# A four-layer graph network: the node stages of layers 1 and 2 written out

## The chip, the cores and the metric

The kernel runs on one core of a Trainium2 chip. The time is the device time of one execution in microseconds; of several executions the median is shown. All five engines of the core work from their own queues: TensorE (PE in the profile), VectorE (DVE), ScalarE (ACT), GpSimd (POOL) and SyncE (SP), which only starts transfers here. They wait for each other by semaphores that the program names.

## The reference

2048 nodes with 512 features, 32768 edges sorted by destination, four layers. Each layer ends in a layer norm of the node rows, and the network's state `x` is the sum of a layer's result and what went in. Cut to what the change touches:

```
layer 1:  msg  = relu(x[src] + edge_attr_64 @ W_e + b_e);  h = (1 + eps) * x + segment_sum(msg, dst)
          h    = silu(batch_norm(h @ W1 + b1));  h = silu(batch_norm(h @ W2 + b2))
          x    = layernorm(x + h)
layer 2:  s0, s1 = up-projections of x (W_up0, W_up1), gathered by src
          products of s0, s1 with an MLP of edge_attr_8 and with edge_attr_4, summed by dst: 8 x 128 features
          x    = layernorm(x + out-projection (W_out0, W_out1) / 10)
layer 3:  h    = x @ W_self.T + (mean over src of x) @ W_neigh.T + bias;  layernorm, gamma, beta
          x    = layernorm(x + h)
```

## The kernel before

All node rows stay in SBUF as `x_res`, 16 tiles of 128 nodes by 512 features. A layer has an edge stage and a node stage. An edge stage goes over 288 slot tiles of 128 edges (18 turns of 16): GpSimd starts an indirect DMA per tile that gathers 128 rows of the table in memory (`gather`, L485, into the eight buffers `gath`), TensorE multiplies by a one-hot matrix, and VectorE adds each pair of tiles into `acc`. The gather of tile T + 8 waits until tile T is used.

A node stage goes over the 16 node tiles. The order on each engine is written out by hand; `turns` (L60) runs a body as first turn, hardware loop, last turn, two nodes in a body.

Layer 1's node stage, after the second product has left h transposed in `hT`: (1) ScalarE applies silu in 128x128 pieces, 64 of them, into `gath2`/`gath3` (`act1`, L799); TensorE transposes four pieces back (`back1`, L1188); VectorE adds them to `x_res` and takes the statistics (`back1`, L1641). (2) When all 16 nodes are through, 16 `bn_aggr` (L1653), one square root (L812), one reciprocal (L1656). (3) VectorE normalises each row twice (`norm1`, L1658): into `gath4`/`gath5` for TensorE and into `x_res`. TensorE transposes (`uturn`, L1199), ScalarE copies out (`keep1`, L821), TensorE projects (`up1`, L1216), ScalarE copies out (L832), SyncE stores into the table (`up`, L409). GpSimd meanwhile clears all of `acc` in one memset (L517). Behind the stage stand two halves of layer 2's edge MLP (L1231 and L866), and then layer 2's edges.

Layer 2's node stage: ScalarE copies a node's 8x128 sums from `acc` to `dn` (`copy2`, L882), TensorE transposes the eight blocks (`turn2n`, L1273), ScalarE copies out (L899), TensorE projects (`nodes2`, L1289), VectorE adds to `x_res` into `dz` (L1746, L1747), takes statistics (L1518, L1521) and normalises (L1526, L1533). SyncE stores the row into layer 3's table (`nodes3`, L437). GpSimd clears `seen` (L522) after the first copy and the first half of `acc` (L524) after the sixteenth. After all products, SyncE loads layer 3's weights (2 MB) and bias, gamma and beta (256 KB each) over `wbuf` (L446 to L448). VectorE waits for all of them (`s_dense`, L1765) before its first one-hot of layer 3.

## Time and profile before

| | us |
|---|---|
| three runs | 2744.77, 2743.88, 2740.82 |
| median | 2743.88 |
| the profiled execution | 2740.82 |
| its span, first to last instruction | 2738.9 |
| layer 1's node stage and what follows it up to layer 2's first edge product | 1448 to 1525 |
| layer 2's edges | 1525 to 2202 |
| layer 2's node stage | 2202 to 2259 |
| from its end to layer 3's first edge product | 2259 to 2278 |
| layer 3's edges | 2278 to 2651 |

Busy shares of the span: PE 87%, PEld 52%, DVE 76%, ACT 48%, POOL 53%. The mean granted TensorE clock is 0.961 of full speed. PEld is the weight load of TensorE; an entry in square brackets at the end of a timeline row is the idle time of the engine ahead of the row and what ended it. "issue" is time in which the engine waited for nothing that the profile shows.

### The profile page before, as it was taken

To read this page: it belongs to the slowest core of one execution; us is meant where nothing else is said; L and a number is where in the kernel's file an instruction comes from. 1 tells how busy PE (TensorE), PEld (TensorE's weight loads), DVE (VectorE), ACT (ScalarE), POOL (GpSimd) and SP (SyncE) were. 2 spreads that over 40 slices of the span, in tenths; PEclk is the share of its full clock that TensorE was granted. 3 is DMA by queue.
4 is the path that set the end of the run, shared out by engine and by line. 5 is a ranking of instruction groups with operands and counts; after the bars stand their busy time and mean duration, and the time that the engine had idled before them with its cause. 6 is when DMAs were issued, how large, how long until landed. Compare 5 with 4: busy or idle time off the path is not lost.

```text
span 2738.9 us, 49593 instructions
## 1 busy us (share of the span) xinstructions
PE 2394.9 (87%) x9340; PEld 1422.9 (52%) x9340; DVE 2075.4 (76%) x5557; ACT 1303.6 (48%) x3440; POOL 1456.3 (53%) x1443
## 2 busy tenths in 40 slices
PE   1977729999949999989997899999999986999987
PEld 0566614444426666644445577777777772333333
DVE  7599928888789999952116799999999974666648
ACT  1588823333256566542317566666666660011005
POOL 4777777777667666620002444444444316777742
PEclk9999969999979999999997899999999998999999
DMA  8422258888857777740001544444454416777761
GB/s 313 116 60 64 61 160 287 287 290 290 251 183 220 219 217 217 211 79 0 0 0 69 154 140 140 140 142 135 142 144 135 126 57 212 207 203 207 207 114 62
DMA packets 222539, 428.78 MB, mean 157 GB/s; under 512 B 100368, under 2 KB 102032, under 8 KB 222352
## 3 DMA queue, kind: packets, MB, share of 16 engines
q0 software_dynamic: 99072, 308.37, 39.8%
q1 hardware_dynamic: 117184, 109.56, 12.3%
q10 hardware_dynamic: 6224, 10.20, 1.1%
q8 instruction: 21, 0.34, 0.1%
q14 instruction: 38, 0.31, 0.0%
HBM read 363.65 MB, written 62.13 MB: 155 GB/s over the span
## 4 chain that ended last, share of the span: by engine, by line
PE 59%; DVE 8%; DMA 7%; issue 5%; ACT 2%; POOL 2%; DVEq 2%; SPq 0%; POOLq 0%; ACTq 0%
PE bank L1263 9%; PE bank L1083 8%; PE bank L1265 7%; PE bank L1089 6%; DMA gath<-nodes,idx 5%; PE bank L1182 4%; PE bank L1169 4%; PE bank L1150 4%; PE bank L1247 3%; PE bank L1248 2%; PE bank L1267 2%; PE bank L1060 2%; DVE msg L1583 2%; PE bank L1325 2%; PE bank L1124 1%
## 5 line engine op out<-in xcount | busy, mean ns | idle before, releaser
L495 POOL DMA_INDIRECT gath<-nodes,idx x864 | 851.1, 985 | 668.1 <-issue 225.4
L862 ACT ACTIVATE scaled<-wbuf,slot 128x128 f32<-128x128 f32 x1152 | 364.2, 387 | 2.0 <-DVE wbuf L1683 1.7
L1089 PE MATMUL bank<-gath,wbuf 128*128 128x512 f32 x576 | 294.4, 618 | 52.1 <-DVE wbuf L1482 26.4
L482 POOL DMA_INDIRECT slots_by_dst<-stage_d,drow x256 | 273.9, 1070 | 115.8 <-issue 78.6
L1265 PEld LDWEIGHTS bank<-prod,scaled 128*128 128x128 f32 x1728 | 238.1, 191 | 138.8 <-issue 138.8
L495 POOL DMA_INDIRECT gath<-projected,idx x272 | 260.1, 956 | 85.3 <-issue 57.3
L1263 PE MATMUL bank<-prod,scaled 128*128 128x512 f32 x576 | 294.6, 593 | 0.0
L1083 PE MATMUL bank<-gath,small 128*128 128x512 f32 x544 | 261.8, 600 | 11.1 <-DVE small L1479 5.2
L1499 DVE TENSOR_TENSOR acc<-acc,bank 128x512 f32 x272 | 186.9, 687 | 95.0 <-PE bank L1083 81.2
L1265 PE MATMUL bank<-prod,scaled 128*128 128x128 f32 x1728 | 239.5, 275 | 0.0
L1150 PE MATMUL bank<-msg,oh 128*128 128x512 f32 x432 | 220.5, 592 | 0.5 <-ACT msg L711 0.5
L1040 PE MATMUL bank<-of_tile,of_lane 128*128 128x272 f32 x1024 | 169.3, 307 | 56.0 <-ACT of_lane L610 55.1
L858 ACT ACTIVATE dot<-gath,slot 128x128 f32<-128x128 f32 x288 | 115.3, 400 | 211.0 <-DVE prod L1705 198.1
L1089 PEld LDWEIGHTS bank<-gath,wbuf 128*128 128x128 f32 x576 | 96.3, 190 | 220.1 <-issue 191.7
L711 ACT ACTIVATE msg<-msg 128x512 f32<-128x512 f32 x216 | 136.3, 631 | 149.0 <-DVE msg L1583 149.0
L1583 DVE TENSOR_TENSOR msg<-bank,gath 128x512 f32<-128x512 f32 x288 | 197.2, 685 | 9.8 <-PE bank L1125 4.7
L1124 PE MATMUL bank<-we_hi,rowT 128*128 128x512 f32 x288 | 196.3, 681 | 8.9 <-DVE msg L1583 7.2
L1730 DVE TENSOR_TENSOR acc<-acc,bank 128x512 f32 x288 | 186.0, 694 | 2.2 <-PE bank L1267 2.1
L1040 PEld LDWEIGHTS bank<-of_tile,of_lane 128*128 128x128 f32 x1024 | 140.6, 188 | 85.4 <-DVE of_lane L1436 56.9
L1083 PEld LDWEIGHTS bank<-gath,small 128*128 128x128 f32 x544 | 96.3, 191 | 128.3 <-issue 91.9
L1508 DVE TENSOR_TENSOR seen<-seen,wbuf 128x256 f32 x144 | 61.6, 428 | 133.0 <-PE bank L1089 130.3
L1702 DVE TENSOR_TENSOR prod<-bank,gath 128x384 f32<-128x384 f32 x288 | 162.1, 563 | 0.0
(243 smaller groups left out, 4777.6 us busy)
## 6 DMA issues: line engine op xcount, KB each, us to landing
acc<-slots_by_dst SPq DMA_DIRECT2D x70, 320.0 KB, 4.7
last_parts<-hidden SPq DMA_DIRECT2D x36, 512.0 KB, 4.5
gath<-nodes,idx POOLq DMA_INDIRECT x864, 3.7
slots_by_dst<-pad_d SPq DMA_DIRECT2D x1, 11520.0 KB, 35.5
hidden<-last_hi SPq DMA_DIRECT2D x72, 128.0 KB
hidden<-last_lo SPq DMA_DIRECT2D x72, 128.0 KB
stage_d<-in_edge_attr SPq DMA_DIRECT2D x32, 256.0 KB
nodes<-gath SPq DMA_DIRECT2D x32, 256.0 KB, 2.0
```

The costliest lines, as they stand in the source:

```text
L482: pool.indirect_dma_start(slots_d, bass.IndirectOffsetOnAxis(ap=drow[:, h, k:k + 1], axis=0), stage_d[:, h, k, :], None).then_inc(sem(f"s_ ...
L495: pool.indirect_dma_start(gath[k][:, :], None, source, bass.IndirectOffsetOnAxis(ap=idx[:, h, k:k + 1], axis=0))\
L862: nc.scalar.activation(scaled[j % 4][:, m, :], oh2[:, k, :], ACT.Copy, scale=y[:, m:m + 1])\
L1040: ins = nc.tensor.matmul(bank[value][:, 0:ST0], of_lane[j % 4][:, value, :], of_tile[j % 4][:, :], start=isinstance(i, int) and i == 0 and ...
L1083: nc.tensor.matmul(bank[j % 4][:, :], oh[:, k, :], gath[k][:, :], start=True, stop=True)\
L1089: nc.tensor.matmul(bank[j // 2 % 4][:, :], oh[:, k, :], gath[k][:, :], start=j % 2 == 0, stop=j % 2 == 1)\
L1124: nc.tensor.matmul(bank[j % 4][:, :], rows, we_hi[:, :], start=True, stop=False)
L1150: nc.tensor.matmul(bank[4 + j // 2 % 2][:, :], oh1[:, j % H8, :], msg[j % 4][:, :], start=j % 2 == 0, stop=j % 2 == 1).then_inc(sem("L1_se ...
L1263: nc.tensor.matmul(bank[b][:, :], o[:, 0, :], q[:, 1:5, :], start=first, stop=last)
L1265: nc.tensor.matmul(bank[2 + b][:, P * m:P * m + P], o[:, 1 + m, :], q[:, 0, :], start=first and m == 0, stop=False, skip_group_check=True)
L1499: v.tensor_tensor(at, at, bank[j % 4][:, :], ALU.add).then_inc(sem("L0_acc"), 1)
L1583: v.tensor_tensor(msg[j % 4][:, :], bank[j % 4][:, :], gath[k][:, :], ALU.add).then_inc(sem("L1_add"), 1)
```

## The change

Layer 1's and 2's node stages lose their loops on ScalarE, TensorE and SyncE (layer 1 also on VectorE). Layer 1: silu in 16 pieces of 128x512, in place in `hT`; the transposes read `hT`; the norm's square root and reciprocal are taken for four nodes at a time; GpSimd normalises `x_res` in place, one row per node, and TensorE reads that; the second half of `acc` is cleared in 16 pieces between the nodes; the three parts of the stage run interleaved (`back1(n)`, `uturn(n - 5)`, `up1(n - 6)`). Layer 2: no copy to `dn`, the transposes read `acc`; the first half of `acc` is cleared once TensorE has transposed eight nodes. Layer 3's W_self, bias and beta are loaded at the start of layer 2's edges, W_neigh and gamma in layer 3 after 64 tiles.

```diff
-        w3 = wbuf[:, 0:4096].rearrange("p (k n) -> p k n", k=8)
-        bias3, gamma3, beta3 = (wbuf[:, 4096 + D * k:4096 + D * (k + 1)] for k in range(3))
+        w_self = wbuf[:, 2048:4096].rearrange("p (k n) -> p k n", k=4)
+        w_neigh = wbuf[:, 0:2048].rearrange("p (k n) -> p k n", k=4)
+        bias3, gamma3, beta3 = wbuf[:, 5120:5632], wbuf[:, 4096:4608], wbuf[:, 6656:7168]
...
+            for n in range(NT):
+                sp.wait_ge(sem("L1_ub"), n + 1)
+                sp.dma_start(table[1][n * P:n * P + P, :], gath[n % 2][:, :]).then_inc(sem(f"L1_st{n % 2}"), 16)
...
             sp.wait_ge(sem("mlp_st"), 64 * HALVES)
+            load(w_self, a["w3"].rearrange("(k p) n -> p k n", p=P)[:, 0:4, :], "s_dense")
+            load(bias3, a["bias"], "s_dense")
+            load(beta3, a["beta"], "s_dense")
             with sp.Fori(1, TURNS - 1) as i:
                 stack2(i)
             stack2(TURNS - 1)
...
-            sp.wait_ge(sem("L2_mm"), NT)
-            load(w3, a["w3"].rearrange("(k p) n -> p k n", p=P), "s_dense")
-            for k, name in enumerate(("bias", "gamma", "beta")):
-                load((bias3, gamma3, beta3)[k], a[name], "s_dense")
+            for n in range(NT):
+                sp.wait_ge(sem("x_norm"), 2 * NT + n + 1)
+                sp.dma_start(table[2][n * P:n * P + P, :], x_res[:, n, :]).then_inc(sem("L2_st"), 16)
+            sp.wait_ge(sem("L3_seg"), 4 * U)
+            load(w_neigh, a["w3"].rearrange("(k p) n -> p k n", p=P)[:, 4:8, :], "s_dense")
+            load(gamma3, a["gamma"], "s_dense")
...
             pool.wait_ge(sem("L1_h2"), 16)
             pool.memset(wbuf[:, 0:768], 0.0).then_inc(sem("s_wz"), 1)
-            pool.memset(acc[:, :], 0.0).then_inc(sem("s_az"), 1)
+            pool.memset(acc[:, 0:NT * D], 0.0).then_inc(sem("s_az"), 1)
+            for n in range(NT):
+                pool.wait_ge(sem("L1_rs"), n + 1)
+                pool.tensor_scalar(x_res[:, n, :], x_res[:, n, :], nmv[:, n, 0:1], nstd[:, n:n + 1], ALU.subtract, ALU.mult)\
+                    .then_inc(sem("x_norm"), 1)
+                pool.memset(own[:, n, :], 0.0).then_inc(sem("s_az"), 1)
             pool.wait_ge(sem("L1_st0"), 16 * (NT // 2))
             gather(2, table[1], "L1_st1", 16 * (NT // 2), "prod")
-            pool.wait_ge(sem("L2_hs"), 1)
+            pool.wait_ge(sem("L2_acc"), NG)
             pool.memset(seen[:, :, :].bitcast(F32), 0.0).then_inc(sem("s_az"), 1)
-            pool.wait_ge(sem("L2_hs"), NT)
+            pool.wait_ge(sem("L2_ntr"), NT // 2)
             pool.memset(acc[:, 0:NT * D], 0.0).then_inc(sem("s_az"), 1)
             gather(3, table[2], "L2_st", 16 * NT, "seg")
+            pool.wait_ge(sem("s_dense"), 16 * 8)
             for n in range(NT):
                 pool.wait_ge(sem("L3_t"), n + 1)
...
+            def silu2(piece):
+                c, g = divmod(piece, 4)
+                at = hT[:, g, c * 512:c * 512 + 512]
+                nc.scalar.activation(at, at, ACT.Silu, bias=bshift[:, g:g + 1], scale=bscale[:, g:g + 1]).then_inc(sem("L1_sT"), 1)
+            def root1(c):
+                act.wait_ge(sem("L1_mv"), 4 * c + 4)
+                nc.scalar.activation(nstd[:, 4 * c:4 * c + 4], nmv[:, 4 * c:4 * c + 4, 1], ACT.Sqrt, bias=eps_ln[:, :])\
+                    .then_inc(sem("L1_std"), 1)
+            def keep1(n):
                 act.wait_ge(sem("L1_utr"), n + 1)
                 wait(act, sem("L1_umm"), n - 1)
+                nc.scalar.activation(gath[6 + n % 2][:, :], bank[2 + n % 2][:, :], ACT.Copy).then_inc(sem("L1_uT"), 1)
...
+            for piece in range(16):
+                silu2(piece)
+            for n in range(4, NT + 6):
+                if n % 4 == 0 and n <= NT:
+                    root1(n // 4 - 1)
+                if 5 <= n < NT + 5:
+                    keep1(n - 5)
+                if n >= 6:
+                    up1(n - 6)
...
+            turned2n(0)
+            turned2n(1)
+            for n in range(NT):
+                if n + 2 < NT:
+                    turned2n(n + 2)
+                root(2, n, n % 2)
...
+            def back1(n):
+                pe.wait_ge(sem("L1_sT"), 4 * (n // 4) + 4)
+                wait(pe, sem("L1_z"), n - 1)
+                for g in range(4):
+                    ins = nc.tensor.transpose(bank[n % 2][:, P * g:P * g + P], hT[:, g, n * P:n * P + P], ident[:, :])
...
+                pe.wait_ge(sem("x_norm"), NT + n + 1)
                 wait(pe, sem("L1_uT"), n - 1)
-                nc.tensor.transpose(bank[2 + s][:, 0:P], gath[4 + s][:, 0:P], ident[:, :])
+                nc.tensor.transpose(bank[2 + s][:, 0:P], x_res[:, n, 0:P], ident[:, :])
...
+            for n in range(NT + 6):
+                if n < NT:
+                    back1(n)
+                if 5 <= n < NT + 5:
+                    uturn(n - 5)
+                if n >= 6:
+                    up1(n - 6)
...
-                pe.wait_ge(sem("L2_hs"), n + 1)
+            def turn2n(n):
+                s = n % 2
                 wait(pe, sem("L2_nT"), (n - 1) * 2)
                 for k in range(8):
-                    ins = nc.tensor.transpose(bank[2 * s + k // 4][:, P * (k % 4):P * (k % 4) + P], dn[s][:, k, :], ident[:, :])
+                    at = n * 2 * D + P * k
+                    ins = nc.tensor.transpose(bank[2 * s + k // 4][:, P * (k % 4):P * (k % 4) + P], acc[:, at:at + P], ident[:, :])
...
-                        pe.wait_ge(sem("s_dense"), 16 * 7)
+                        pe.wait_ge(sem("s_dense"), 16 * 6)
                         pe.wait_ge(sem("L3_xT"), n + 1)
                         wait(pe, sem("L3_kept"), n * 2)
-                    ins = nc.tensor.matmul(bank[7][:, :], dnT[0][:, k, :], w3[:, k, :], start=k == 0, stop=k == 3)
+                    ins = nc.tensor.matmul(bank[7][:, :], dnT[0][:, k, :], w_self[:, k, :], start=k == 0, stop=k == 3)
...
+            pe.wait_ge(sem("s_dense"), 16 * 8)
...
+            def inverse1(c):
+                dve.wait_ge(sem("L1_std"), c + 1)
+                v.reciprocal(nstd[:, 4 * c:4 * c + 4], nstd[:, 4 * c:4 * c + 4]).then_inc(sem("L1_rs"), 4)
+            for n in range(NT):
+                dve.wait_ge(sem("L1_btr"), n + 1)
+                v.tensor_tensor(x_res[:, n, :], x_res[:, n, :], bank[n % 2][:, :], ALU.add).then_inc(sem("L1_z"), 1)
+                dve.wait_ge(sem("L1_z"), n + 1)
+                step(v.bn_stats(nst[:, n, :], x_res[:, n, :]))
+                v.bn_aggr(nmv[:, n, :], nst[:, n, :]).then_inc(sem("L1_mv"), 1)
+                if n % 4 == 0 and n > 0:
+                    inverse1(n // 4 - 1)
+            inverse1(NT // 4 - 1)
+            dve.wait_ge(sem("s_az"), 1 + NT)
             dve.wait_ge(sem("x_norm"), 2 * NT)
             def onehot2(i, jj):
...
+            dve.wait_ge(sem("s_az"), 3 + NT)
+            dve.wait_ge(sem("s_dense"), 16 * 6)
```

## Rows read from the trace of the kernel before

**Rows 1.** The page, part 4: shares by engine of the chain that ended last.
```profile
PE 59%; DVE 8%; DMA 7%; issue 5%; ACT 2%; POOL 2%; DVEq 2%; SPq 0%; POOLq 0%; ACTq 0%
```

**Rows 2.** Windows: stretch, length, engines busy (us, x), TensorE clock, DMA share, GB/s.
```profile
1478.00:1484.00 6.00, 6.00 (x30) 5.63 (x31) 4.43 (x9) 2.39 (x4) 0.00 (x0) 0.54 0.12 45
1484.00:1500.00 16.00, 16.00 (x137) 15.66 (x137) 12.03 (x23) 11.96 (x22) 0.00 (x0) 1.00 0.44 165
```

**Rows 3.** Timeline of ScalarE, layer 1's node stage: start, us, what [idle before].
```profile
1447.99 24.73 ACT L805 ACTIVATE gath<-hT,bshift,bscale 128x128 f32<-128x128 f32 x64
1472.74 1.28 ACT L812 ACT_TABLE_LOAD   x1
...
1504.52 0.60 ACT L832 ACTIVATE gath<-bank 128x512 f32<-128x512 f32 x1 [0.95 <-DMA nodes<-gath]
```

**Rows 4.** Timeline of ScalarE: the wide silu of the first batch norm.
```profile
1330.57 11.38 ACT L781 ACTIVATE acc<-acc,bshift,bscale 128x512 f32<-128x512 f32 x16
```

**Rows 5.** Timeline of VectorE, layer 1: two additions, the averages, the reciprocal.
```profile
1450.84 0.69 DVE L1646 TENSOR_TENSOR x_res<-x_res,bank 128x512 f32<-128x512 f32 x1 [3.36 <-PE bank L1194]
...
1452.38 0.69 DVE L1646 TENSOR_TENSOR x_res<-x_res,bank 128x512 f32<-128x512 f32 x1
...
1475.38 1.17 DVE L1653 BATCH_NORM_AGGREGATE nmv<-nst 128x2 f32<-128x6 f32 x16
1476.92 0.25 DVE L1656 RECIPROCAL nstd<-nstd 128x16 f32<-128x16 f32 x1 [0.37 <-ACT nstd L812]
```

**Rows 6.** Timeline of TensorE: back-transposes; later one node of transposes and projection.
```profile
1449.69 1.11 PE L1194 MATMUL bank<-ident,gath 128*128 128x128 f32 x4 [5.46 <-ACT gath L805]
...
1483.84 0.27 PE L1206 MATMUL bank<-ident,gath 128*128 128x128 f32 x1
...
1484.29 1.06 PE L1223 MATMUL bank<-wup,gath 128*128 128x128 f32 x8
1485.18 0.27 PE L1206 MATMUL bank<-ident,gath 128*128 128x128 f32 x1
```

**Rows 7.** Groups by line: GpSimd's two-input products of layer 3's last stage.
```profile
L530 POOL TENSOR_TENSOR gath<-gath,wbuf 128x512 f32<-128x512 f32 x16 | 20.4, 1272 | 72.8 <-ACT gath L961 72.8
```

**Rows 8.** Timeline of GpSimd: layer 1's clear, layer 2's second clear.
```profile
1444.97 13.76 POOL L517 MEMSET acc<- 128x16384 f32 x1
...
2242.82 6.92 POOL L524 MEMSET acc<- 128x8192 f32 x1 [35.53 <-ACT dn L889]
```

**Rows 9.** Timelines and a window, head of layer 2's node stage: ScalarE, TensorE.
```profile
2202.66 2.00 ACT L889 ACTIVATE dn<-acc 128x1024 f32<-128x1024 f32 x2 [6.54 <-DVE acc L1730]
...
2203.86 3.54 PE L1282 MATMUL bank<-ident,dn 128*128 128x128 f32 x16 [2.82 <-ACT dn L889]
...
2222.33 1.04 PE L1282 MATMUL bank<-ident,dn 128*128 128x128 f32 x8
...
2203.00:2207.00 4.00, 3.14 (x15) 3.17 (x16) 0.00 (x0) 2.83 (x5) 3.23 (x1) 0.59 0.00 0
```

**Rows 10.** Timeline of VectorE, layer 2's node stage: two of the normalisations.
```profile
2224.97 0.55 DVE L1533 TENSOR_SCALAR x_res<-wbuf,mv,rstd 128x512 f32 x1
...
2244.41 5.61 DVE L1533 TENSOR_SCALAR x_res<-wbuf,mv,rstd 128x512 f32 x1
```

**Rows 11.** Timeline, into layer 3's edges: VectorE, then GpSimd's gathers.
```profile
2277.45 0.87 DVE L1482 TENSOR_SCALAR wbuf<-iota,slot 128x128 f32<-128x128 f32 x4 [18.73 <-DMA wbuf<-in_beta]
...
2261.72 0.95 POOL L495 DMA_INDIRECT gath<-nodes,idx  x1 [11.98 <-DMA nodes<-x_res]
2262.97 0.94 POOL L495 DMA_INDIRECT gath<-nodes,idx  x1 [0.30 <-issue]
...
2280.70 0.94 POOL L495 DMA_INDIRECT gath<-nodes,idx  x1 [9.27 <-PE bank L1089]
```

**Rows 12.** Groups by line, GpSimd, 2280 to 2640 us.
```profile
L495 POOL DMA_INDIRECT gath<-nodes,idx x280 | 272.1, 972 | 95.7 <-issue 50.3 <-PE bank L1089 44.8 <-ACT idx L925 0.6
```

**Rows 13.** The chain in order of time, layer 3's last gather: start, us, what.
```profile
2638.26 11.32 DMA gath<-nodes,idx
```

More of the change, by code:

```diff
@@ L797, in _ @@
             act.wait_ge(sem("L1_bn"), 2)
-            def act1(i):
-                for s in range(2):
-                    n = i * 2 + s
-                    wait(act, sem("L1_btr"), n - 1)
-                    for g in range(4):
-                        ins = nc.scalar.activation(gath[2 + s][:, P * g:P * g + P], hT[:, g, bass.ds(n * P, P)], ACT.Silu,
-                                                   bias=bshift[:, g:g + 1], scale=bscale[:, g:g + 1])
-                    ins.then_inc(sem("L1_sT"), 1)
@@ L825, in up1 @@
-            def up1(i):
-                for s in range(2):
-                    n = i * 2 + s
-                    keep1(i, s + 1)
-                    act.wait_ge(sem("L1_umm"), n + 1)
-                    wait(act, sem(f"L1_st{s}"), i * 16)
-                    nc.scalar.activation(gath[s][:, :], bank[4 + s][:, :], ACT.Copy, scale=P ** -0.5).then_inc(sem("L1_ub"), 1)
-            turns(act, NT // 2, up1)
+                nc.scalar.activation(gath[6 + n % 2][:, :], bank[2 + n % 2][:, :], ACT.Copy).then_inc(sem("L1_uT"), 1)
@@ new lines, in up1 @@
+            def up1(n):
+                act.wait_ge(sem("L1_umm"), n + 1)
+                wait(act, sem(f"L1_st{n % 2}"), n // 2 * 16)
+                nc.scalar.activation(gath[n % 2][:, :], bank[4 + n % 2][:, :], ACT.Copy, scale=P ** -0.5).then_inc(sem("L1_ub"), 1)
+            for piece in range(16):
[7 more added lines that the diff above has]
+                    up1(n - 6)
@@ L899, in turned2n @@
                     nc.scalar.activation(dnT[s][:, 4 * b:4 * b + 4, :], bank[2 * s + b][:, :], ACT.Copy).then_inc(sem("L2_nT"), 1)
-            copy2(0, 0)
-            copy2(0, 1)
-            turned2n(0, 0)
-            copy2(0, 2)
-            turned2n(0, 1)
-            def nodes2(i):
-                for s in range(2):
-                    n = i * 2 + s
-                    copy2(i, s + 3)
-                    turned2n(i, s + 2)
-                    root(2, n, s)
-            turns(act, NT // 2, nodes2, last=2)
+            turned2n(0)
[4 more added lines that the diff above has]
+                root(2, n, n % 2)
             def idx3(i, hh):
@@ L1186, in _ @@
             turns(pe, 4, second1)
-            def back1(i):
-                for s in range(2):
-                    n = i * 2 + s
-                    pe.wait_ge(sem("L1_sT"), n + 1)
-                    wait(pe, sem("L1_z"), n - 1)
-                    for g in range(4):
-                        ins = nc.tensor.transpose(bank[s][:, P * g:P * g + P], gath[2 + s][:, P * g:P * g + P], ident[:, :])
-                    ins.then_inc(sem("L1_btr"), 1)
-            turns(pe, NT // 2, back1)
-            def uturn(i, ss):
-                at_n = ahead(i, ss, 2, NT // 2)
-                if at_n is None:
-                    return
-                _, s, n = at_n
-                pe.wait_ge(sem("L1_xn"), n + 1)
+            def back1(n):
[3 more added lines that the diff above has]
+                    ins = nc.tensor.transpose(bank[n % 2][:, P * g:P * g + P], hT[:, g, n * P:n * P + P], ident[:, :])
+                ins.then_inc(sem("L1_btr"), 1)
@@ L1210, in uturn, with up1 @@
                 ins.then_inc(sem("L1_utr"), 1)
+            def up1(n):
+                s = n % 2
+                pe.wait_ge(sem("L1_uT"), n + 1)
+                wait(pe, sem("L1_ub"), n - 1)
+                for m in range(4):
+                    ins = nc.tensor.matmul(bank[4 + s][:, P * m:P * m + P], gath[6 + s][:, P * m:P * m + P],
+                                           wup[:, min(m, 1), :], start=True, stop=True)
+                ins.then_inc(sem("L1_umm"), 1)
             pe.wait_ge(sem("s_wup"), 32)
@@ L1213, in _ @@
             pe.wait_ge(sem("L1_ev2"), 16)
-            uturn(0, 0)
-            def up1(i):
-                for s in range(2):
-                    n = i * 2 + s
-                    uturn(i, s + 1)
-                    pe.wait_ge(sem("L1_uT"), n + 1)
-                    wait(pe, sem("L1_ub"), n - 1)
-                    for m in range(4):
-                        ins = nc.tensor.matmul(bank[4 + s][:, P * m:P * m + P], gath[6 + s][:, P * m:P * m + P],
-                                               wup[:, min(m, 1), :], start=True, stop=True)
-                    ins.then_inc(sem("L1_umm"), 1)
@@ L1351, in _ @@
                 for k in range(4, 8):
[L1352 removed]
+                    ins = nc.tensor.matmul(bank[4 + s][:, :], dnT[s][:, k, :], w_neigh[:, k - 4, :], start=k == 4, stop=k == 7)
                 ins.then_inc(sem("L3_mm"), 1)
```

103 lines of the change are left out of this document (17 added, 86 removed).

## The prediction

> **What bounds the kernel now.** I read the page's chain of waits first: TensorE holds 59% of it, VectorE 8%, transfers 7% [rows 1]. Those are the edge stages, and the change leaves their instructions alone. So I went on to the three places that it does touch, by timelines of single engines. The reader is to see this in them.
>
> Layer 1's node stage. ScalarE works without a gap on 64 narrow silus for 24.73 us, and a table load follows [rows 3]; only then come the square root and the reciprocal [rows 5], and only then the second half of the stage, which ends with ScalarE's last copy at 1505.1 [rows 3]. What stands behind it (layer 2's edge MLP) begins on ScalarE and TensorE when they are through, so a shift of that end goes on one for one.
>
> Layer 2's node stage. TensorE idles until ScalarE's first copy is made [rows 9]; after that VectorE sets the pace, one node in (2244.41 - 2224.97) / 7 = 2.78 us. One of its normalisations takes 5.61 us instead of 0.55 [rows 10]: it ends when GpSimd's clear of 6.92 us ends [rows 8].
>
> Into layer 3. VectorE stands 18.73 us for the transfer of beta. GpSimd issued eight gathers from 2261.72 on and then idled until 2280.70, because no buffer came free [rows 11]. From there to 2640 it issues 280 gathers in 272.1 + 95.7 us, one in 1.31 us, and of its idle time next to nothing is more than the 0.30 us between two issues [rows 11, 12]: layer 3's edges run at GpSimd's pace.
>
> **The change, part by part.** *Silu.* 16 wide pieces take 11.38 us where they were traced [rows 4], 0.71 each. Four must be through before the first transpose: 1448.0 + 2.8 = 1450.8, 1.1 us later than now. All are through at 1459.4, with the table load (1.28) at 1460.7.
>
> *Statistics.* VectorE spends 1.54 us from one addition to the next [rows 5], and now also one average: 1.17 / 16 = 0.07, with its wait about 0.1, so 1.65 in all. The first addition comes at 1450.8 + 1.2 (four transposes, low clock, rows 6) = 1452.0. Four nodes are through at 1458.6, so the root waits for ScalarE: 1460.7 + 0.3, and the reciprocal 0.25, make 1461.3.
>
> *GpSimd's normalisation* is not in the trace: one input of 512 elements. Its ends are a clear of 512 elements, 6.92 / 16 = 0.43 and some overhead, 0.52 [rows 8], and the product with two inputs, 1.27 [rows 7]. I take the middle, 0.9, since neither is nearer. A node then costs GpSimd 0.9 + 0.52 + 0.1 = 1.5 us. Where the Trainium skill says (GPSIMD Engine Reference, 4.1 Engine selection) that operations of one input run at roughly line rate there, the row would cost about what the clear does; the stage would end 1.5 us earlier than below.
>
> *The interleaved rounds.* The first normalised row stands at 1461.3 + 0.9 = 1462.2. From here TensorE does a back-transpose, a transpose and a projection in each round: 0.45 + 0.45 + 0.89 at the full clock [rows 6], with hand-offs 1.9 us, against GpSimd's 1.5 and VectorE's 1.65. So TensorE is the bound, and it starts at its lower level: in the kernel before it was busy throughout 1478 to 1484 at 0.54 of full speed and had 1.00 after that [rows 2]. Six such microseconds do the work of three: 2.8 us lost. Ten rounds end at 1462.2 + 19.0 + 2.8 = 1484.0. At the nodes 8 and 12 TensorE waits for the new group (root, reciprocal, first row), about 1 us each: 1486.0. VectorE's last node: 1487.5; root, reciprocal and hand-offs: 1488.3. GpSimd's last four rows, 4 x 1.42 - 0.52 + hand-offs = 5.3: 1493.6. The last row's transpose 0.45, copy 0.6 [rows 3], projection 0.89, copy 0.6 and four hand-offs of 0.2: 1496.9. Against 1505.1 that is **8.2 us** less; with 0.52 or 1.27 for the row, 9.7 or 6.7.
>
> Queued behind the new waits: GpSimd's gathers of layer 2 stand behind sixteen rows and clears, but need the last store anyway, later than those. TensorE's back-transposes stand behind uturn's wait for GpSimd, and VectorE waits for them: that is the price of the group waits above. The pieces of the clear lie between the rows; only the last of 0.52 is beside work. The first half of the clear takes 6.9 us from 1445 and is over long before GpSimd's first row. SyncE's unrolled stores have the same waits: nothing.
>
> VectorE's additions read `x_res` beside GpSimd's reads of it, which no row of before shows. If each held the other up by a whole row, a node would cost VectorE 1.65 + 0.9 = 2.55 for the eleven nodes left, 28 us from 1460.3, and the stage would end at 1498.3: 1.4 us worse. The Trainium skill (SBUF, Who interferes with whom) says that VectorE with at most one SBUF input outside its two-port modes does not contend; the additions take their other input from PSUM. By that, nothing.
>
> *Layer 2's head.* Without the copy TensorE can start at 2202.7 instead of 2203.86 [rows 9]: 1.15 us. Its 16 transposes took 3.54 us at 0.59 of the clock, after an idle stretch of 2.8 us [rows 9]; now the idle is 1.6. If the clock holds, 1.8 more are gained; I don't count on it. ScalarE's other fifteen copies (2.00 for two, rows 9) lay beside VectorE: nothing.
>
> *The moved clear.* It is released after the eighth node's transposes: the row at 2222.33 is that one, so 2223.4 on the old scale, to 2230.3. VectorE's normalisation at 2224.97 [rows 10] would then wait 5.35 us, where one waits 5.61 - 0.55 = 5.06 now: 0.3 worse. Anywhere within a node of 2.78 the wait is 4.1 to 6.9, so between 1.0 better and 1.9 worse. The clear of `seen` still ends before VectorE's first node. The one long row fits an exclusive hold of the port. The Trainium skill (SBUF, Who interferes with whom) has VectorE's `tensor_scalar` in a two-port mode and GpSimd lock each other out for a whole instruction; it speaks against a gain from clearing earlier. If the lock were not the cause, the stall could vanish (rival 5).
>
> *Layer 3's start.* W_self, bias and beta (1.5 MB) now go out early in layer 2, ahead of the next load of the MLP's rows on SyncE's queue. All 2.75 MB of them landed within 18.7 us [rows 11]; those rows are needed some 35 us after the stage's start (16 tiles), so nothing. If that cover failed it would cost TensorE the excess once, a few microseconds. VectorE's one-hots are then ready at 2259; the ninth gather goes out behind the eighth, 2261.72 + 8 x 1.25 = 2271.7, instead of 2280.70: **9.0 us**, and the stage keeps GpSimd's pace, so it arrives. TensorE could gain 12 at its first tile, but waits for gathers then. W_neigh and gamma (1.25 MB) pass during layer 3's edges: 0 to 1 us. Behind them on SyncE are only the outputs.
>
> **Sum.** 8.2 + 1.15 - 0.3 + 9.0 = 18.1 us. The profiled execution took 2740.82 (span 2738.9), so it would take 2722.7; it was the fastest of the three. On their median, 2743.88, the forecast is **2725.8**. Bounds: layer 1 gives 6.7 to 9.7, layer 2 -0.75 to 3.95 (0.85 taken, with -1.6 or +1.3 for the stall, +1.8 for the clock), layer 3 8 to 9; the forecast's own range is 2721 to 2730.
>
> **Rivals.** (1) GpSimd's row is dearer than its two-input product, say 2.0 us. Its round is 2.6: 1461.3 + 16 x 2.6 - 0.5 + 3.3 = 1505.7, and layer 1 gains nothing: 2743.88 - 9.85 + 0.6 = 2734.6. For it: no row shows the instruction. Against: one input less than at 1.27. (2) TensorE stays at its lower level in the rounds: 10 x 3.6 and then six of 2.7, ending at 1462.2 + 36 + 16.2 + 1.5 = 1516: 11 us later, 2745. Against: TensorE is busy all through, as when it rose [rows 2]. (3) The other side: GpSimd's row at 3.2 us. Round 3.8, end 1524.9, 19.8 later: 2743.88 - 9.85 + 19.8 = 2753.8. Zero is at 2.56 us for the row, a measurable loss from 2.9. (4) Layer 3 gives its head start back: its last gather took 11.32 us to land [rows 13], so transfers bound the end, and if they did so for long, the 9.0 are gone: 2734.8. Against: that latency is the exception, and the gathers in the tail start earlier too. (5) The clear hits nothing: 5.35 us more gained, 2720.4. Against: VectorE has a normalisation every 2.78 us and the clear lasts 6.92.
>
> **Chances.** Forecast 0.67, (1) 0.12, (2) 0.04, (3) 0.04, (4) 0.07, (5) 0.06. A measurement here tells no change from about 0.2%, 5.5 us. Faster: 0.67 + 0.12 + 0.07 + 0.06 = 0.92; within: 0.04; slower: 0.04. The range takes in rivals 1, 4 and 5: 2718 to 2736.
>
> **What would show it.** After: ScalarE's silu row near 11.4 us; GpSimd's normalisation row near 0.9; TensorE's granted clock 1.00 from about 1470 on; the last copy of layer 1 near 1497; one VectorE normalisation of 5 to 7 us in layer 2's node stage, now near its fifth node; no gap over 1.5 us between GpSimd's eighth and ninth gathers of layer 3. Wrong would be: a GpSimd row over 1.3, TensorE at 0.5 after 1475, or a gap that reappears further down in layer 3.

## The result, and the profile after

| | before | after |
|---|---|---|
| median (14 runs each) | 2741.29 us (2737.67 to 2745.91) | 2735.68 us (2729.60 to 2739.20) |
| the profiled execution | 2740.82 us | 2737.06 us |
| its span | 2738.9 us | 2735.3 us |

The ratio is 0.9977, with a 95% interval of 0.9968 to 0.9985: 5.6 us less, where 18.1 less was forecast. A later batch with the same kernel gave 2734.00 against 2740.17 (0.9980, 0.9971 to 0.9989). So the change is a gain that can just be measured, and a third of what was expected.

The table below divides the span at the same events in the trace of before and in two traces of the changed kernel. "Last add" is VectorE's last addition into `acc` in layer 2; layer 2's first edge product is VectorE's first one.

| us | before | after | after, again |
|---|---|---|---|
| start to layer 1's first silu | 1447.99 | 1451.16 | 1448.75 |
| first silu to last copy of layer 1 | 57.13 | 59.08 | 59.85 |
| from there to layer 2's first edge product | 21.29 | 20.77 | 19.05 |
| to the last add | 676.21 | 676.66 | 676.12 |
| to layer 3's first gather | 59.10 | 56.69 | 56.66 |
| first to ninth gather | 18.98 | 10.11 | 10.17 |
| ninth to 288th gather | 357.56 | 362.70 | 361.60 |
| to the end | 100.64 | 98.13 | 101.00 |

The first and last rows differ between the two traces of one kernel (by 2.4 and 2.9 us) about as much as from before: these are differences from one execution to the next. Of the rest, layer 1 was to give 8.2 us and costs 2 to 2.7; layer 2's node stage gives 2.4; the ninth gather comes 8.8 earlier in its stage, as forecast; and 4 to 5 us of that are gone again at the 288th.

*Layer 1.* The timelines of ScalarE and GpSimd in the changed kernel answer to [rows 3, 8] (start us, us, engine, line, operation; in brackets the idle time before and what ended it):

```profile
1451.16 11.39 ACT L800 ACTIVATE hT<-hT,bshift,bscale 128x512 f32<-128x512 f32 x16
1462.56 1.28 ACT L804 ACT_TABLE_LOAD   x1
1463.86 0.30 ACT L804 ACTIVATE nstd<-nmv,eps_ln 128x4 f32<-128x4 f32 x1
...
1509.64 0.60 ACT L815 ACTIVATE gath<-bank 128x512 f32<-128x512 f32 x1 [0.35 <-PE bank L1181]
```

```profile
1502.43 2.08 POOL L512 TENSOR_SCALAR x_res<-x_res,nmv,nstd 128x512 f32<-128x512 f32 x1
1504.45 0.53 POOL L514 MEMSET acc<- 128x512 f32 x1
1504.95 2.08 POOL L512 TENSOR_SCALAR x_res<-x_res,nmv,nstd 128x512 f32<-128x512 f32 x1
```

Silu takes 11.39 us instead of 24.73. But a normalised row costs GpSimd 2.08 us, and with its piece of the clear a new row comes every 2.53 us (1502.43 to 1504.95). TensorE waits for it in each round, as its timeline shows; the chain of waits (second fence: start, us, what; only its longest pieces) says the same for the second half of the stage:

```profile
1499.52 0.33 PE L1170 MATMUL bank<-ident,x_res 128*128 128x128 f32 x1 [0.96 <-POOL x_res L512]
...
1502.04 0.33 PE L1170 MATMUL bank<-ident,x_res 128*128 128x128 f32 x1 [0.96 <-POOL x_res L512]
```

```profile
1487.29 2.08 POOL x_res L512
1489.83 2.06 POOL x_res L512
...
1504.98 2.07 POOL x_res L512
1507.76 1.86 PE bank L1181 x16
```

From 1487.29 to 1507 the chain is GpSimd's rows, with the pieces of the clear between them. Before that it runs through TensorE's rounds and VectorE's statistics, with one or two rows of GpSimd at the head of each group of four nodes. In before, ScalarE's narrow silus and then the stores held that place.

*Layer 2's head.* TensorE's transposes and the window over them answer to [rows 9]; the third fence is VectorE's first instruction of the stage:

```profile
2207.73 1.97 PE L1244 MATMUL bank<-ident,acc 128*128 128x128 f32 x16 [1.64 <-DVE acc L1674]
```

```profile
2207.00:2209.00 2.00, 1.27 (x12) 1.27 (x13) 0.67 (x2) 0.14 (x1) 1.26 (x1) 1.00 0.00 0
```

```profile
2212.17 0.29 DVE L1690 SCALAR_TENSOR_TENSOR wbuf<-bank,x_res 128x128 f32<-128x128 f32 x1 [4.49 <-PE bank L1257]
```

VectorE idles 4.49 us ahead of its first node instead of 6.68. The granted clock is 1.00 after 1.64 us of idling, where it was 0.59 after 2.82 [rows 9], so sixteen transposes take 1.97 us and not 3.54. The moved clear and the normalisation that it hits answer to [rows 8, 10]:

```profile
2226.29 6.93 POOL L521 MEMSET acc<- 128x8192 f32 x1 [15.04 <-PE bank L1244]
...
2228.33 5.17 DVE L1493 TENSOR_SCALAR x_res<-wbuf,mv,rstd 128x512 f32 x1 [0.15 <-DVE rstd L1486]
```

*Into layer 3.* GpSimd's eighth and ninth gathers answer to [rows 11]:

```profile
2264.36 0.96 POOL L487 DMA_INDIRECT gath<-nodes,idx  x1 [31.14 <-DMA nodes<-x_res]
...
2273.21 0.96 POOL L487 DMA_INDIRECT gath<-nodes,idx  x1 [0.30 <-issue]
2274.47 0.96 POOL L487 DMA_INDIRECT gath<-nodes,idx  x1 [0.30 <-issue]
```

The gap is gone. What is new can be read from the durations: 0.96 us for each gather, where [rows 11] have 0.94 and 0.95.

### The profile page after: what moved, and what is told of

The parts are those of the page before. It is cut to its first block, busy times and chain, and to the rows that moved or that the text cites. A ratio compares the mean times of both kernels' runs of the same rounds, so it can differ in the third digit from the quotient of the medians.

```text
span 2735.3 us, 49046 instructions
## 1 busy us (share of the span) xinstructions
PE 2387.9 (87%) x9340; PEld 1417.0 (52%) x9340; DVE 2057.6 (75%) x5528; ACT 1276.8 (47%) x3379; POOL 1504.0 (55%) x1475
## 4 chain that ended last, share of the span: by engine, by line
PE 55%; DVE 11%; DMA 8%; issue 6%; POOL 2%; DVEq 2%; ACT 2%; POOLq 0%; SPq 0%; ACTq 0%
PE bank L1229 7%; PE bank L1054 7%; PE bank L1060 6%; DMA gath<-nodes,idx 6%; PE bank L1231 6%; PE bank L1153 4%; PE bank L1140 4%; PE bank L1121 3%; PE bank L1213 3%; PE bank L1214 2%; PE bank L1233 2%; PE bank L1031 2%; DVE msg L1543 2%; DMA gath<-projected,idx 2%; PE bank L1095 1%
```

## The experiments

Each kernel was timed in the same batch as before. The stage time below is from layer 1's first silu to its last copy in that kernel's trace.

| kernel | median, us | before in its batch | ratio, 95% interval | stage |
|---|---|---|---|---|
| layer 1's part alone | 2745.58 | 2741.61 | 1.0019 (1.0010 to 1.0027) | 59.36 |
| without layer 1's part | 2731.07 | 2741.61 | 0.9966 (0.9954 to 0.9978) | 56.89 |
| VectorE normalises | 2722.37 | 2741.61 | 0.9936 (0.9922 to 0.9950) | 48.19 |
| ScalarE clears in layer 2 | 2733.24 | 2741.61 | 0.9971 (0.9960 to 0.9982) | 59.54 |
| W_neigh in pieces | 2732.01 | 2740.17 | 0.9970 (0.9958 to 0.9981) | 59.36 |
| the last three together | 2714.55 | 2740.17 | 0.9909 (0.9894 to 0.9924) | 48.56 |
| the changed kernel again | 2734.00 | 2740.17 | 0.9980 (0.9971 to 0.9989) | 59.85 |
| together, with small rows | 2715.50 | 2741.35 | 0.9904 (0.9888 to 0.9921) | 47.90 |
| together, small rows early | 2712.65 | 2741.35 | 0.9887 (0.9870 to 0.9903) | 48.01 |
| GpSimd's row of 160 elements | 2721.44 | 2741.35 | 0.9921 (0.9904 to 0.9937) | 47.03 |

**Layer 1's part alone, and the change without it.** The first is the kernel before with only the hunks of layer 1's node stage, the second the changed kernel with the old stage.

> The kernel before with the layer 1 part of the change alone (wide silu, groups of four, interleaved rounds, GpSimd's rows, the clear in pieces). Theory A, GpSimd's row at 2.08 us sets the round (2.08 + 0.52 beside the clear's piece): the stage's last copy comes 57 to 59 us after the first silu, as in the kernel before (57.13) or 2 later, and the time is 0 to 3 us above the kernel before. Theory B, the stage did get shorter as forecast and the 12 us that are missing were lost elsewhere: 8 us below the kernel before.

> The changed kernel with the old node stage of layer 1; only the parts in layers 2 and 3 are left. Theory A: layer 2's head gives 1 to 2.5, layer 3's start 9, of which some 5 are given back in layer 3's edges (the ninth to the last gather took 5.1 us longer in the trace of after): 6 to 8 us below the kernel before, and 1 to 3 below the changed kernel. Theory B, layer 1's stage is worth 8 us and layers 2 and 3 worth nothing: at or above the kernel before.

Alone, layer 1's part makes the kernel 4.0 us slower; without it the change gives 10.5. The two add up to 6.5, near the 5.6 and 6.2 of the whole. So nothing of a gain in layer 1 was lost later: there was none. The second kernel gains more than the 6 to 8 us expected, because hardly anything is given back in layer 3: 358.54 us from the ninth to the last gather, 1.0 above before, where 5 were expected. The loss of the first is somewhat above what theory A allowed (up to 3), and the trace shows where it comes from: the stage is 2.2 us longer, the stretch behind it 0.9 shorter, and from layer 3's first gather to its last it takes 380.43 us instead of 376.54, although layer 3 is untouched here. Layer 3's program is that of before, so layer 1's part does something to layer 3; this became the second question.

**VectorE normalises.**

```diff
-                pool.wait_ge(sem("L1_rs"), n + 1)
-                pool.tensor_scalar(x_res[:, n, :], x_res[:, n, :], nmv[:, n, 0:1], nstd[:, n:n + 1], ALU.subtract, ALU.mult)\
-                    .then_inc(sem("x_norm"), 1)
-                pool.memset(own[:, n, :], 0.0).then_inc(sem("s_az"), 1)
+            pool.memset(acc[:, :], 0.0).then_inc(sem("s_az"), 1)
...
+            for n in range(NT + 5):
+                if n >= 5:
+                    norm1(n - 5)
```

`norm1` is GpSimd's instruction on VectorE; addition and statistics of node n follow it in the round.

> The changed kernel, but VectorE normalises layer 1's rows, row n - 5 in round n (0.55 us each where the trace has it), and GpSimd clears all of acc in one piece before. Theory A (GpSimd's row sets the round): VectorE's round becomes about 1.52 + 0.57 = 2.1 us for eleven nodes, TensorE's is 1.9, the last row stands near 43 us after the first silu and the last copy at 46 to 48 instead of 59.1: 11 to 13 us less than the changed kernel. Rival, TensorE's rounds and the group waits bound the stage anyway: the last copy at 55 or later, at most 4 us less.

The last copy comes 48.2 us after the first silu, and the time is 13.3 us below the changed kernel's 2735.68 (11.6 below its repeat). The timeline of VectorE shows a round, and that of ScalarE the end:

```profile
1473.54 0.68 DVE L1610 TENSOR_TENSOR x_res<-x_res,bank 128x512 f32<-128x512 f32 x1
1474.26 0.69 DVE L1612 BATCH_NORM_STATS2 nst<-x_res 128x6 f32<-128x512 f32 x1
...
1475.09 0.52 DVE L1602 TENSOR_SCALAR x_res<-x_res,nmv,nstd 128x512 f32<-128x512 f32 x1
1475.73 0.69 DVE L1610 TENSOR_TENSOR x_res<-x_res,bank 128x512 f32<-128x512 f32 x1
```

```profile
1497.92 0.60 ACT L810 ACTIVATE gath<-bank 128x512 f32<-128x512 f32 x1 [0.74 <-DMA nodes<-gath]
```

The same instruction costs VectorE 0.52 us, a quarter of GpSimd's, and its round is 2.19 us (1473.54 to 1475.73), against 2.53 with GpSimd's rows. The last copy now waits for a store.

**Why a row costs GpSimd 2.08 us.** A small kernel runs each form four times in a row, GpSimd alone. It computes nothing of the reference.

> A small kernel of GpSimd's operations by themselves, four of each on 128x512 float32: clear, copy, tensor_scalar with one operation (constant, then per-partition scalar), with two operations (constants, then per-partition scalars, then in place), the two-input product, and the row on 256 elements; then VectorE's row alone and beside GpSimd's. Theory A, the row costs by its operations: one operation near 1.0 to 1.3 us, two near 2.07. Theory B, the per-partition scalars cost: 2.07 with them, about 1 without. Theory C, in place costs: 2.07 in place, less to another tile. Theory D, in the large kernel it is VectorE that holds it up: 1.0 or less here. Beside GpSimd's row VectorE's row in its two-port form should take up to 2 us, alone 0.3 to 0.6.

The timeline of GpSimd (four instructions to a row; L80 is the copy, L83 and L86 one operation, L89 and L92 two, L95 in place, L98 the two-input product, L101 256 elements, L109 the row beside VectorE's):

```profile
13.27 1.92 POOL L77 MEMSET o<- 128x512 f32 x4 [12.85 <-DMA std<-in_x]
15.25 2.28 POOL L80 COPY o<-x 128x512 f32<-128x512 f32 x4
17.62 5.88 POOL L83 TENSOR_SCALAR o<-x 128x512 f32<-128x512 f32 x4
23.60 6.19 POOL L86 TENSOR_SCALAR o<-x,mean 128x512 f32<-128x512 f32 x4
29.88 7.61 POOL L89 TENSOR_SCALAR o<-x 128x512 f32<-128x512 f32 x4
37.59 8.25 POOL L92 TENSOR_SCALAR o<-x,mean,std 128x512 f32<-128x512 f32 x4
45.94 8.25 POOL L95 TENSOR_SCALAR ip<-ip,mean,std 128x512 f32<-128x512 f32 x4
54.27 4.92 POOL L98 TENSOR_TENSOR o<-x,y 128x512 f32<-128x512 f32 x4
59.30 4.84 POOL L101 TENSOR_SCALAR o<-x,mean,std 128x256 f32<-128x256 f32 x4
...
66.58 8.69 POOL L109 TENSOR_SCALAR o<-x,mean,std 128x512 f32<-128x512 f32 x4
```

Divided by four: clear 0.48 us, copy 0.57, `tensor_scalar` with one operation and a constant 1.47, with a scalar per partition 1.55, with two operations and constants 1.90, with two and scalars per partition 2.06, in place the same 2.06, and the two-input product 1.23. Theories C and D fall, and so does B: with constants in place of the scalars a row still costs 1.90. The cost lies in being a `tensor_scalar` at all (0.9 us above the copy), then in the second operation (0.43 to 0.51); the scalars per partition add 0.08 to 0.16. Theory A has the direction right but not the size of one operation (1.0 to 1.3 expected). Even one operation costs more than the product with two inputs, so counting inputs, as the prediction did, orders these instructions the wrong way. The expected 2 us for a VectorE row beside GpSimd's didn't come: none took more than 0.79 (last section).

**GpSimd's row of 160 elements.** This leaves 352 of 512 columns of layer 1's result not normalised; everything else is the changed kernel.

```diff
-                pool.tensor_scalar(x_res[:, n, :], x_res[:, n, :], nmv[:, n, 0:1], nstd[:, n:n + 1], ALU.subtract, ALU.mult)\
+                pool.tensor_scalar(x_res[:, n, 0:160], x_res[:, n, 0:160], nmv[:, n, 0:1], nstd[:, n:n + 1], ALU.subtract, ALU.mult)\
```

> The changed kernel with GpSimd's row cut to 160 of its 512 elements (the other 352 stay as they are, not normalised), near 0.9 us by the probe (2.06 us for 512, 1.21 for 256). It gives the prediction's row its price and leaves all else, so it tests the other steps of the forecast for layer 1. If only the price of the row was wrong: last copy 48 to 50 us after the first silu (forecast 48.9, measured 59.1 to 59.9 with the whole row), 9 to 11 us less than the changed kernel, near 2724. If the rounds, the group waits or TensorE's clock would have eaten the gain anyway: 53 us or more.

GpSimd's timeline and ScalarE's last copy:

```profile
1473.60 0.90 POOL L512 TENSOR_SCALAR x_res<-x_res,nmv,nstd 128x160 f32<-128x160 f32 x1 [3.96 <-DVE nstd L1603]
...
1497.26 0.60 ACT L815 ACTIVATE gath<-bank 128x512 f32<-128x512 f32 x1 [0.71 <-DMA nodes<-gath]
```

The row costs exactly the 0.90 us of the prediction, and the stage takes 47.0 us; the forecast was 1496.9 - 1448.0 = 48.9. The stage is a little shorter than the 48 to 50 expected. The time is 14.2 us below the changed kernel (12.6 below its repeat, both timed in other batches), more than the 9 to 11 expected. The rest of the working for layer 1 was sound to 2 us; the price of the row alone turned it over.

**W_neigh in pieces.**

```diff
-            sp.wait_ge(sem("L3_seg"), 4 * U)
-            load(w_neigh, a["w3"].rearrange("(k p) n -> p k n", p=P)[:, 4:8, :], "s_dense")
+            for k in range(4):
+                sp.wait_ge(sem("L3_seg"), 4 * U + 2 * U * k)
+                load(w_neigh[:, k, :], a["w3"].rearrange("(k p) n -> p k n", p=P)[:, 4 + k, :], "s_dense")
+            sp.wait_ge(sem("L3_seg"), 12 * U)
             load(gamma3, a["gamma"], "s_dense")
```

> The changed kernel with W_neigh loaded in four pieces of 256 KB after 64, 96, 128 and 160 tiles of layer 3, gamma after 192. Theory: the large load takes the gathers' bandwidth in one stretch, which costs the 2 us by which gathers 48 to 88 are later than in the kernels that load it before layer 3 (53 to 53.7 against 51.2 us for these forty). In pieces: 51 to 52 for these forty, 1 to 2 us less in all. Rival, the same bytes cost the same wherever they lie: no change. The gathers: near 0.987 us each in layer 3, if GpSimd's normalisation rows slow them.

In the changed kernel GpSimd idles at three places in the stretch of the load:

```profile
2360.57 0.96 POOL L487 DMA_INDIRECT gath<-nodes,idx  x1 [0.75 <-PE bank L1060]
2362.27 0.96 POOL L487 DMA_INDIRECT gath<-nodes,idx  x1 [0.75 <-PE bank L1060]
2364.71 0.96 POOL L487 DMA_INDIRECT gath<-nodes,idx  x1 [1.48 <-PE bank L1060]
```

That is 2.08 us above the usual 0.30. The five other traces with the load in one piece have 1.2 (ScalarE clears), 2.0 (row of 160 elements), 2.4 (without layer 1's part), 2.8 (VectorE's rows) and 3.4 (the changed kernel again) there. With the pieces, as in before and with layer 1's part alone, no idle time from 2320 to 2395 is above 0.31, and gathers 48 to 88 take 51.2 us instead of 53.7. So the load is the cause and its being in one piece is what costs. The timed difference (2.0 us to the repeat of its batch) has the size expected, but the intervals overlap, so by time alone it is not shown. (The gathers' durations are taken up below: their mean is 0.978 us here, where 0.987 was expected.)

**ScalarE clears in layer 2.**

```diff
-            pool.wait_ge(sem("L2_ntr"), NT // 2)
-            pool.memset(acc[:, 0:NT * D], 0.0).then_inc(sem("s_az"), 1)
...
+                    nc.scalar.activation(acc[:, n * 2 * D:(n + 1) * 2 * D], acc[:, n * 2 * D:(n + 1) * 2 * D], ACT.Copy, scale=0.0)\
+                        .then_inc(sem("s_cz"), 1)
```

> The changed kernel, but in layer 2's node stage ScalarE clears the first half of acc (eight pieces of 128x1024 behind its copies) and GpSimd does nothing there. If VectorE's one long normalisation (5.17 us in the changed kernel) is the price of GpSimd's clear, no normalisation is above 0.6 us there and 4 to 5 us go, unless ScalarE's added 8 pieces (near 1 us each) make it later than VectorE's 2.8 us a node. If the stall has another cause (ScalarE's root, a semaphore), it stays and the time is that of the changed kernel.

All normalisations of the stage, from that kernel's trace and then from the changed kernel's (duration in ns: least, median, most):

```profile
L1497 DVE TENSOR_SCALAR x_res<-wbuf,mv,rstd x16: 545/546/548, 2216.4 to 2256.6; 128x512 f32 x12, 128x512 f32<-128x512 f32 x4
```

```profile
L1493 DVE TENSOR_SCALAR x_res<-wbuf,mv,rstd x16: 545/546/5167, 2216.7 to 2261.5; 128x512 f32 x12, 128x512 f32<-128x512 f32 x4
```

The stall is gone, and layer 3's first gather comes 52.07 us after the last add instead of 56.69: the 4.6 us are there. GpSimd's clear was the cause. The time fell by 2.4 us against the changed kernel's median in another batch, less than the 4 to 5 expected and with overlapping intervals, so the gain is shown in the trace and not in the time. In the kernel with all three edits the clear and the pieces together give 7.8 us over VectorE's rows alone; in the two traces 5.5 of them lie ahead of layer 3's first gather and 1.7 between the ninth and the last.

**All three edits together, and the gathers.**

> The changed kernel with three edits together: VectorE normalises layer 1's rows, ScalarE clears the first half of acc in layer 2, W_neigh comes in four pieces of 256 KB and gamma behind them. Sum of the pieces, if they stand apart: rows 13 us (measured alone), clear 2 to 4.6, pieces 2: 17 to 20 us less than the changed kernel, near 2717. And on the gathers: in the traces so far the index gathers of layer 3 take 0.97 us each where GpSimd ran no normalisation row (before, without layer 1's part, VectorE's rows) and 0.987 where it ran them (after, layer 1's part alone, ScalarE's clear). If GpSimd's rows are the cause, this kernel has 0.966 to 0.971; if it is chance from one execution to the next, either can come.

> The changed kernel once more, to see which differences between the two traces return. If GpSimd's rows slow the gathers behind them: layer 3's near 0.987 us each again, the ninth to the last gather 362 to 363 us. If that was chance: anything from 0.966 on. The clock of the last 80 us and the 3 us by which layer 1's silu began later are expected to differ from execution to execution.

2714.55 us: 25.6 us below before and 19.5 below the changed kernel's repeat in the same batch, within the 17 to 20 expected, and a larger gain than the forecast's 18.1. The gathers answer the second question if one goes by the least and the median of the durations, which a few long ones don't move. First fence: before; then the changed kernel; then the three edits (2300 to 2600 us in all):

```profile
L495 POOL DMA_INDIRECT gath<-nodes,idx x236: 942/946/1334, 2300.2 to 2599.7; - x118
```

```profile
L487 POOL DMA_INDIRECT gath<-nodes,idx x231: 953/960/1312, 2299.9 to 2599.5; - x116
```

```profile
L489 POOL DMA_INDIRECT gath<-nodes,idx x234: 942/949/1277, 2300.3 to 2599.0; - x117
```

By the mean both expectations fail: it is 0.976 us here and 0.976 in the repeat, so it doesn't tell the two apart. A mean takes in gathers that were held up. The least and the median were taken up only after the mean had failed; by them the two groups don't overlap, and the small rows below test it with a figure named beforehand. All twelve traces (2300 to 2600 us; the last column is the whole stretch from the ninth to the 288th gather, us):

| kernel | GpSimd's `tensor_scalar`s in layer 1 | W_neigh | least / median, us | stretch |
|---|---|---|---|---|
| before | none | ahead of layer 3 | 0.942 / 0.946 | 357.6 |
| layer 1's part alone | rows | ahead of layer 3 | 0.952 / 0.957 | 362.6 |
| without layer 1's part | none | one piece | 0.942 / 0.946 | 358.5 |
| VectorE normalises | none | one piece | 0.940 / 0.946 | 359.3 |
| changed kernel, two traces | rows | one piece | 0.953, 0.952 / 0.960 | 362.7, 361.6 |
| ScalarE clears in layer 2 | rows | one piece | 0.952 / 0.957 | 362.8 |
| GpSimd's row of 160 elements | short rows | one piece | 0.952 / 0.957 | 362.0 |
| W_neigh in pieces | rows | pieces | 0.952 / 0.957 | 358.9 |
| all three edits | none | pieces | 0.942 / 0.949 | 357.6 |
| small rows | small rows | pieces | 0.952 / 0.957 | 361.2 |
| small rows early | none (at the start) | pieces | 0.942 / 0.947 | 356.9 |

In layer 1, ahead of the rows, the faster three quarters average 0.945 to 0.948 us in all of them. The stretch follows less strictly than the single gather: pairs that differ by GpSimd's rows or small rows lie 1.3 us apart (the pieces against all three edits) up to 5.1 (layer 1's part alone against before).

**Small rows.** In the kernel with the three edits GpSimd also runs sixteen such instructions of 128x4 elements that nobody reads, in the place of its rows in layer 1, or at the start of its program.

```diff
+            for n in range(NT):
+                pool.tensor_scalar(tiny[:, 4 * n:4 * n + 4], ident[:, 4 * n:4 * n + 4], ident[:, n:n + 1], ident[:, n + 1:n + 2],
+                                   ALU.subtract, ALU.mult).then_inc(sem("tiny"), 1)
```

> The kernel with the three edits, and in GpSimd's program, where its normalisation rows of layer 1 stood, sixteen two-operation tensor_scalars of 128x4 elements (scalars per partition) into a tile that nothing reads; their own time lies under ScalarE's silu. Without rows the faster three quarters of layer 3's gathers took 0.947 to 0.948 us each in four traces, with rows 0.957 to 0.960 in five; layer 1's gathers, ahead of the rows, 0.946 to 0.948 in all. If it is the instruction and not its size: 0.957 or more in layer 3, 0.947 in layer 1, and 2 to 5 us more than the kernel with the three edits. If it is GpSimd's time beside VectorE and ScalarE in layer 1, or chance: 0.948 in layer 3 and no difference.

> The same sixteen small rows, but at the start of GpSimd's program, ahead of the first scatter. If such an instruction slows every indirect transfer behind it for good: 0.957 or more already in layers 0 and 1. If what it leaves behind is pushed out again (by the additions between layers 0 and 1, by the clears): 0.947 there. If the order in the program where the rows stand relative to the gathers of their layer matters: layer 0 slow, later layers not.

In layer 1's place, and then early:

```profile
L490 POOL DMA_INDIRECT gath<-nodes,idx x233: 952/957/1374, 2299.6 to 2599.4; - x117
```

```profile
L490 POOL DMA_INDIRECT gath<-nodes,idx x236: 942/947/1426, 2299.8 to 2599.3; - x118
```

So it is neither the size of the instruction nor the time that it takes: the gathers behind the small rows take 10 ns more each by least and median, and 361.16 us pass from the ninth to the last gather instead of 357.57 (three edits) and 356.90 (small rows early). The faster three quarters average 0.956 us in layer 3, just under the 0.957 named, and 0.946 in layer 1. Run at the start, the same instructions leave no trace in any layer: 0.945 us already in layer 0 (0.945 in before, 0.947 with the three edits). The times speak less clearly. Small rows cost 1.0 us over the kernel with the three edits, timed in another batch, where 2 to 5 were expected; 2715.50 and 2712.65 differ in the right direction, with overlapping intervals. That it takes a `tensor_scalar` is likely but not fully shown: sixteen two-input additions stand ahead of layer 1's gathers in every kernel and clears ahead of layer 2's, and neither has this effect, but small instructions of another kind were not run in the same place. What it is that such an instruction leaves behind, and what takes it away again when it stands early, isn't settled; between the early rows and layer 0's gathers there are only 256 scatters.

## Why the prediction was wrong, point by point

- **GpSimd's row, the step that failed.** The prediction put it between the clear (0.52) and the two-input product (1.27) and took 0.9, because it has "one input less". It is 2.08 us in the kernel and 2.06 alone, outside the bounds. That is the prediction's rival 1 (2.0 us, round 2.6, no gain in layer 1, 2734.6 us), which had a chance of 0.12: measured are a round of 2.53 and 2735.68 us. The round is the rival's; that the time agrees to 1 us is partly luck. From before's median of fourteen runs the rival would give 2732.0, and the missing 3.6 are what it didn't have: a stage 1.7 us longer still and 4.6 given back in layer 3, less 2.8 gained elsewhere. The wide range, 2718 to 2736, holds the measured time by 0.3 us only because it took in this rival; the forecast's own, 2721 to 2730, doesn't. The argument against the rival, the number of inputs, doesn't hold: one operation on one input already costs 1.47, more than the product's 1.23. The Trainium skill (GPSIMD Engine Reference, 4.1 Engine selection) has operations of one input run at roughly line rate: the copy does (0.57 beside the clear's 0.48), the `tensor_scalar` doesn't.
- **The rest of layer 1** was right to 2 us: with a row of 0.90 the stage took 47.0 us instead of 48.9. It was right along the way too, not only at the end: in that trace the first row ended 14.3 us after the first silu (forecast 14.2), TensorE waited 1.0, 1.0 and 0.8 us for the new groups (forecast about 1 each), and its round was 1.79 us (forecast 1.9), which is where the 2 us lie. Silu was forecast at 11.4 and took 11.39. VectorE's spacing was forecast at 1.65 and was 1.52.
- **TensorE's clock** rose just before 1472. The silu began 3.2 us later in this trace than in before, so that is 21 us after it where 22 were forecast. But it fell back once, behind a wait of 1.99 us for GpSimd's first row of the second group, which the prediction had not foreseen; by the last window it cost some 1.6 us (4.00 at 0.59). All five traces with whole rows on GpSimd have this fall. With the row of 160 elements TensorE idled 1.01 us at that place, and the granted clock stayed at 1.00 from 1470 to 1499, as it did with VectorE's rows. The windows (busy times of PE, PEld, DVE, ACT, POOL, then the granted clock):

```profile
1470.00:1472.00 2.00, 2.00 (x12) 2.00 (x11) 0.28 (x2) 0.60 (x1) 2.00 (x2) 0.52 0.03 8
1472.00:1476.00 4.00, 4.00 (x37) 3.77 (x35) 3.20 (x7) 2.72 (x6) 2.67 (x3) 1.00 0.34 129
1476.00:1478.00 2.00, 0.25 (x3) 0.01 (x1) 1.57 (x4) 0.45 (x1) 1.89 (x1) 1.00 0.36 137
1478.00:1482.00 4.00, 3.76 (x20) 3.76 (x21) 0.47 (x1) 1.20 (x2) 4.00 (x5) 0.59 0.00 1
```

- **No contention between VectorE's additions and GpSimd's rows**: right. The additions take 0.65 to 0.69 us whether GpSimd runs rows beside them or, as with VectorE's rows, none. That agrees with the Trainium skill (SBUF, Who interferes with whom) for one input from PSUM. The price named for the other case, 1.4 us, doesn't follow from its own terms: VectorE's last node would have come at 1488.4 in place of 1487.5, 0.9 later.
- **Layer 2's head**: 1.15 us were counted and 1.8 left as the other end. The clock held, and VectorE's idle time fell by 2.2, so the term was 1.0 us too small, by what was left out for the clock.
- **The moved clear**: forecast 0.3 us worse (a wait of 5.35), measured 0.4 better (5.17 - 0.55 = 4.62 against 5.06), inside its bounds. It hit one normalisation, the fifth, as forecast, and ScalarE's clear showed it to be the cause.
- **Layer 3's start**: forecast 9.0, measured 8.9 and 8.8. Right.
- **W_neigh's load during layer 3**: taken as nothing, with 0 to 1 as bounds. In one piece it makes GpSimd idle for 1.2 to 3.4 us in six traces; in four pieces no such idle time is seen. That is also the third sign of being wrong that the prediction named, a gap further down in layer 3; the first two, a row over 1.3 us and a low clock after 1475, came as well.
- **A step that was missing**: GpSimd's rows make layer 3's gathers 10 to 14 ns dearer each. Over 280 gathers that is an estimate of 3 to 4 us; the traces that differ by it show 1.3 to 5.1. Rival 4 said that the head start would be given back to transfers. About half of it was, 4.6 of 8.8 us, and only the part with W_neigh's load to transfers.
- **The sum.** On the average of the two traces after: -18.1, +10.5 for the stage (-8.2 forecast, +2.3 measured), -1.4 in the stretch behind it (not forecast, and not the same in the two traces: over some 20 us there the granted clock is 0.54 in before and in the first, 0.65 in the second), -1.6 for head and clear, +0.2 for the ninth gather, +4.6 within layer 3: -5.7 before rounding. Measured are -5.6 and -6.2. The sum leaves out the start, layer 2's edges and the end, which are +1.1 together in these two traces and change from one execution to the next, so that it agrees this closely is partly chance. The forecast of 2725.8 missed 2735.68 by 9.9 us: 12.5 in the change, less 2.6 because its base, the median of three runs, lay that much above the median of fourteen.

## What to carry to other kernels

Before an elementwise step is moved to GpSimd, time that very instruction: the number of inputs doesn't order the costs, and two per-partition operations on 512 elements took 2.06 us there against 0.52 on VectorE. An engine that gets such an instruction in each round may come to set the round, and then wide silus and interleaving are worth nothing; here VectorE could take it, since 1.52 us a node and the row made a round of 2.19 us, still below GpSimd's 2.53. And a stage that runs at the pace of a queue of gathers keeps a head start only as long as neither a large load nor the gathers' own issue gets dearer: follow the difference to the last gather, not to the first.

## What the hardware did that was not expected

- GpSimd's `tensor_scalar` on 128x512 float32 costs 1.47 to 2.06 us, more than its two-input product (1.23) and up to 3.6 times its copy (0.57); on 256 elements 1.21, so an estimate of 0.36 us and 3.3 ns for each element, which the rows of 160 elements (0.90) and of 4 (0.37) fit.
- Sixteen of them, even of four elements, make each later index gather 10 ns longer (least duration 0.942 to 0.952 us), still in layer 3, over 0.8 ms later; at the program's start they don't. The reason is open.
- VectorE's normalisation is held up until GpSimd's clear of 6.93 us has ended (5.17 instead of 0.55), but beside GpSimd's own rows in the small kernel four of them took 2.70 us in all (0.546 to 0.792 each) and GpSimd's four 8.69 instead of 8.25. No VectorE row waited for a whole GpSimd row of 2.06.
